# A second staging tile for moved queries, transfers spread over the pairs of heads, and inverse sums spread by ScalarE

### What does this kernel compute?

```python
mod = (silu(c) @ wmod).reshape(8, 6, 1, -1)       # sa, ca, ga, sb, cb, gb
h = layernorm(x) * (1 + ca) + sa
fused = h @ w_kv_a                                # query latent 192, key latent 64, rotary key 64
q = (rmsnorm(fused[..., :192]) @ w_qb).reshape(b, s, 16, 128 + 64)
kv = (rmsnorm(fused[..., 192:256]) @ w_kvb).reshape(b, s, 16, 128 + 128)
# rotary embedding on the last 64 of q and on the rotary key
probs = softmax(where(causal, q_full @ k_full.T / sqrt(192), -1e30))
x = x + ga * ((probs @ v).reshape(b, s, 16 * 128) @ w_o)
h = layernorm(x) * (1 + cb) + sb
x = x + gb * (routed_experts(h) + shared_expert(h))
```

### What does the change do?

`qstage` becomes two tiles, used by even and odd pairs; `latent_high` of pair p waits for the landing of pair p-2 in place of p-1. To make room `h2T` shares the tile of `hT`, and `chosen` that of `ohs`. On the SyncE queue the other transfers (input, stores of rows and batch, gates, modulation) are issued one after each pair's move; the loop now turns between the moves of pairs 4 and 5, and the last turn stands outside of it. `widen` moves from GpSimd to ScalarE, where it stands between the last exponentials of a step and the first copy of its probabilities. On GpSimd `shared` moves behind the rotary part of pair 3.

```diff
-        h2T = sb("h2T", [P, 2, S])
+        h2T = hT
-        qstage = sb("qstage", [P, 4, S], F32R)
+        qstage = [sb(f"qstage{k}", [P, 4, S], F32R) for k in range(2)]
...
-            for p in range(3):
-                move_query(0, p, p < 2)
-            gate_rows(0)
-            with sp.Fori(0, B - 1) as b:
-                n = b + 1
-                sp.wait_ge(h1_ready, n)
-                sp.wait_ge(res_ready, n)
+            def load_x(n):
+                wait_alone(sp, h1_ready, n)
+                wait_alone(sp, res_ready, n)
                 sp.dma_start(x_in[:], rows(xr, n)).then_inc(x_landed, 16)
-                for p in range(3, NPAIR):
+
+            def batch(b, n, more):
+                for p in range(5, NPAIR):
                     move_query(b, p)
+                    if p == 5:
+                        gate_rows(b)
                 for p in range(2):
                     move_query(n, p)
                 store_rows(b)
                 move_query(n, 2)
+                if more:
+                    load_x(n + 1)
+                move_query(n, 3)
                 store_batch(b)
+                move_query(n, 4)
                 load_modb(n)
-                gate_rows(n)
...
-            def query_rotary(g, w=None):
+            def query_rotary(g, slot):
                 wait_alone(pool, turned_ready, g + 1)
                 pool.tensor_tensor(qr[:, 0, :], qr[:, 0, :], qr[:, 1, :], ALU.add).then_inc(rope_ready, 1)
-                if w is not None:
-                    widen(w)
...
                 if not fresh:
-                    act.wait_ge(q_landed[(p + 1) % 2], landed(b, p - 1) if p else landed(b - 1, NPAIR - 1))
-                act.activation(qstage[:, 0, :], PS[:, LATBANK, :], ACT.Copy).then_inc(lath_ready, 1)
+                    act.wait_ge(q_landed[p % 2], landed(b, p - 2) if p >= 2 else landed(b - 1, p + NPAIR - 2))
+                act.activation(qstage[p % 2][:, 0, :], PS[:, LATBANK, :], ACT.Copy).then_inc(lath_ready, 1)
...
+            def widen(g):
+                act.wait_ge(inv_ready, g + 1)
+                act.activation(wide[:].rearrange("p (t h d) -> p h t d", t=NT, h=2),
+                               prec[:].rearrange("p (h t) -> p h t", h=2).unsqueeze(3).to_broadcast(
+                                   [P, 2, NT, KL]), ACT.Copy).then_inc(wide_ready, 1)
...
                 exps(g, (5, 6, 7))
+                widen(g)
                 group_out(g, 0)
                 group_out(g, 1)
```

More of the change, by code:

```diff
@@ L172, in adaln_block @@
         qr = sb("qr", [P, 2, S])
-        qstage = sb("qstage", [P, 4, S], F32R)
+        qstage = [sb(f"qstage{k}", [P, 4, S], F32R) for k in range(2)]
         qT = [sb(f"qT{k}", [P, 2, 2, S], F32R) for k in range(2)]
-        ql1t = qstage[:, 3, :]
+        ql1t = qstage[1][:, 3, :]
         probs = sb("probs", [P, sum(UW)])
@@ L209, in adaln_block @@
         taken = sb("taken", [P, NT, NE])
-        chosen = sb("chosen", [P, NT * TOPK, NE])
+        chosen = ohs[:].rearrange("p t k e -> p (t k) e")
         seatk = sb("seatk", [P, NT * TOPK])
@@ L439, in store_rows @@
             def store_rows(b):
-                sp.wait_ge(h2_ready, b + 1)
+                wait_alone(sp, h2_ready, b + 1)
                 sp.dma_start(rows(h2_dram, b)[:, :, 0:H], h2[:]).then_inc(h2_out, 16)
             def move(p, hl, lo, head, frm, n):
-                src = qstage[frm:frm + n, 2 * hl:2 * hl + 2, :].bitcast(F32)
+                src = qstage[p % 2][frm:frm + n, 2 * hl:2 * hl + 2, :].bitcast(F32)
                 sp.dma_start(qT[p % 2][lo:lo + n, :, head, :].bitcast(F32), src).then_inc(q_landed[p % 2], 16)
@@ L460, in store_batch @@
             def store_batch(b):
-                sp.wait_ge(base_ready, b + 2)
+                wait_alone(sp, base_ready, b + 2)
                 sp.dma_start(rows(outr, b), base[:]).then_inc(base_out, 16)
@@ L483, in _ @@
                 move_query(n, 2)
+                if more:
+                    load_x(n + 1)
+                move_query(n, 3)
                 store_batch(b)
+                move_query(n, 4)
                 load_modb(n)
-                gate_rows(n)
-            for p in range(3, NPAIR):
+            for p in range(5):
+                move_query(0, p, p < 2)
+                if p == 2:
+                    load_x(1)
+            with sp.Fori(0, B - 2) as b:
+                batch(b, b + 1, True)
+            batch(B - 2, LAST, False)
+            for p in range(5, NPAIR):
                 move_query(LAST, p)
+            gate_rows(LAST)
             sp.wait_ge(scattered, LAST * NT * TOPK * 16)
@@ L548, in roots_post @@
                 root(rstd2[:, 3:], mv2[:, 3:, 1], LN_EPS, eps2, rs2_ready, 2 * b + 1)
[L550 to L554, removed]
-            def query_rotary(g, w=None):
+            def query_rotary(g, slot):
                 wait_alone(pool, turned_ready, g + 1)
                 pool.tensor_tensor(qr[:, 0, :], qr[:, 0, :], qr[:, 1, :], ALU.add).then_inc(rope_ready, 1)
-                if w is not None:
-                    widen(w)
                 wait_alone(pool, peh_ready, g + 1)
-                pool.tensor_tensor(qstage[:, 3, :], qr[:, 0, :], qstage[:, 2, :].bitcast(F32),
+                pool.tensor_tensor(qstage[slot][:, 3, :], qr[:, 0, :], qstage[slot][:, 2, :].bitcast(F32),
                                    ALU.subtract).then_inc(pel_ready, 1)
@@ L629, in between @@
                 roots_post(b)
-                query_rotary(n * NPAIR)
+                query_rotary(n * NPAIR, 0)
                 rows_scaled(b)
-                query_rotary(n * NPAIR + 1)
+                query_rotary(n * NPAIR + 1, 1)
                 rows_shifted(b, n)
                 counts(b, False)
-                query_rotary(n * NPAIR + 2, n * NPAIR)
-                shared(b)
+                query_rotary(n * NPAIR + 2, 0)
                 for p in range(1, NPAIR - 2):
-                    query_rotary(n * NPAIR + p + 2, n * NPAIR + p)
+                    query_rotary(n * NPAIR + p + 2, p % 2)
+                    if p == 1:
+                        shared(b)
                     scatter(b, p)
@@ L641, in between @@
                     root_h1(n + 1)
-                widen(n * NPAIR + NPAIR - 2)
-                widen(n * NPAIR + NPAIR - 1)
                 pool.wait_ge(scattered, n * NT * TOPK * 16)
@@ L647, in _ @@
             for p in range(NPAIR):
-                query_rotary(p, p - 2 if p >= 2 else None)
+                query_rotary(p, p % 2)
             root_h1(1)
-            widen(NPAIR - 2)
-            widen(NPAIR - 1)
             with pool.Fori(0, B - 2) as b:
@@ L1125, in latent_high @@
                 if not fresh:
-                    act.wait_ge(q_landed[(p + 1) % 2], landed(b, p - 1) if p else landed(b - 1, NPAIR - 1))
-                act.activation(qstage[:, 0, :], PS[:, LATBANK, :], ACT.Copy).then_inc(lath_ready, 1)
+                    act.wait_ge(q_landed[p % 2], landed(b, p - 2) if p >= 2 else landed(b - 1, p + NPAIR - 2))
+                act.activation(qstage[p % 2][:, 0, :], PS[:, LATBANK, :], ACT.Copy).then_inc(lath_ready, 1)
             def rotary_high(b, p):
                 act.wait_ge(rope_ready, b * NPAIR + p + 1)
-                act.activation(qstage[:, 2, :], qr[:, 0, :], ACT.Copy).then_inc(peh_ready, 1)
+                act.activation(qstage[p % 2][:, 2, :], qr[:, 0, :], ACT.Copy).then_inc(peh_ready, 1)
             def exps(g, units):
@@ L1250, in middle @@
                 if pre:
-                    latent_high(n, 1)
+                    latent_high(n, 1, not post)
                     rotary_high(n, 1)
@@ L1375, in q_rope, with q_low @@
                 return [first, lambda: swapped(0, KL), lambda: swapped(KL, 0).then_inc(turned_ready, 1)]
-            def q_low(g):
+            def q_low(g, slot):
                 dve.wait_ge(lath_ready, g + 1)
-                dve.tensor_tensor(qstage[:, 1, :], PS[:, LATBANK, :], qstage[:, 0, :].bitcast(F32),
+                dve.tensor_tensor(qstage[slot][:, 1, :], PS[:, LATBANK, :], qstage[slot][:, 0, :].bitcast(F32),
                                   ALU.subtract).then_inc(latl_ready, 1)
@@ L1434, in step @@
                 if rope:
-                    q_low(g + 2)
+                    q_low(g + 2, p % 2)
                 if more and p in (NPAIR - 4, NPAIR - 3):
@@ L1486, in last_seats @@
                 ch.step(dve.tensor_scalar(taken[:], rank, 1.0, None, ALU.add))
-                ch.step(dve.tensor_tensor(chosen[:].rearrange("p (t k) e -> p t k e", k=TOPK), oh[:],
+                ch.step(dve.tensor_tensor(chosen.rearrange("p (t k) e -> p t k e", k=TOPK), oh[:],
                                           taken[:].unsqueeze(2).to_broadcast([P, NT, TOPK, NE]), ALU.mult))
-                ch.step(dve.tensor_reduce(seatk[:], chosen[:], AX.X, ALU.add))
+                ch.step(dve.tensor_reduce(seatk[:], chosen, AX.X, ALU.add))
                 for t in range(NT):
@@ L1628, in middle @@
                         part()
```

(4 more changed lines are left out.)

### What does the profiler show before the change?

One profiled execution on the slowest core, in us unless ns is written; L12 is line 12 of the kernel. 1 busy time (PEld: TensorE's weight loads), 2 busy tenths in 40 slices (PEclk: granted clock), 3 DMA queues, 4 the chain that ended last, 5 costly groups with the idle time before them and its releaser, 6 DMA issues.

```text
span 1272.0 us, 23491 instructions
## 1 busy us (share of the span) xinstructions
PE 1141.7 (90%) x6444; PEld 865.9 (68%) x6444; DVE 781.3 (61%) x2404; ACT 624.8 (49%) x1840; POOL 479.5 (38%) x524
## 2 busy tenths in 40 slices
PE   5698998999989998999989998999989999898693
PEld 3576776777667766777667766777667767776462
DVE  3566656665766567665767567665767568664541
ACT  2256634665356634655356534555356535563120
POOL 1222115450445324450445324450445325442364
PEclk8799999999999999999989999999989999999897
DMA  9352205540353205440353105340353205530793
GB/s 303 94 131 67 68 5 141 105 100 1 82 134 86 47 17 138 95 99 1 83 133 90 43 18 137 94 99 1 83 133 87 46 17 137 96 83 1 211 248 40
DMA packets 87555, 114.34 MB, mean 90 GB/s; under 512 B 16346, under 2 KB 51096, under 8 KB 87456
## 3 DMA queue, kind: packets, MB, share of 16 engines
q1 hardware_dynamic: 68416, 98.56, 32.0%
q0 software_dynamic: 7168, 6.20, 2.5%
q10 hardware_dynamic: 11872, 8.65, 2.5%
HBM read 35.56 MB, written 15.11 MB: 40 GB/s over the span
## 4 chain that ended last, share of the span: by engine, by line
PE 39%; DVE 13%; issue 12%; DMA 11%; SPq 10%; ACT 8%; POOL 4%; ACTq 2%; DVEq 1%; POOLq 0%
DMA qT<-qstage 9%; SPq L445 9%; PE PS L805 6%; PE PS L784 4%; ACT probs L1136 4%; PE PS L963 3%; PE PS L942 3%; PE PS L934 3%; PE PS L763 2%; PE PS L765 2%; PE PS L764 2%; DVE pT L1401 2%; PE PS L913 2%; PE PS L915 2%; POOL tab_dram L621 1%
## 5 line engine op out<-in xcount | busy, mean ns | idle before, releaser
L1136 ACT ACTIVATE probs<-probs,nmax 128x512 f32<-128x512 f32 (+3 forms) x512 | 282.8, 554 | 195.6 <-DVE nmax L1387 192.8
L1387 DVE CUSTOM_DVE_ANT_0 probs<-PS,cmask 128x512 f32<-128x512 f32 (+3 forms) x512 | 231.0, 488 | 119.6 <-PE PS L765 92.2
L763 PE MATMUL PS<-kTh,qT 128*128 128x512 f32 (+3 forms) x512 | 182.2, 356 | 27.0 <-DVE nmax L1387 21.8
L784 PE MATMUL PS<-ident,probs 128*128 128x128 f32 x1280 | 167.0, 278 | 26.9 <-ACT pT L1145 16.5
L784 PEld LDWEIGHTS PS<-ident,probs 128*128 128x128 f32 x1280 | 139.3, 141 | 49.6 <-ACT pT L1145 22.9
L559 POOL TENSOR_TENSOR qr<-qr 128x512 f32<-128x512 f32 x64 | 81.5, 1274 | 236.1 <-DVE qr L1373 235.9
L764 PE MATMUL PS<-kTl,qT 128*128 128x512 f32 (+3 forms) x512 | 167.4, 327 | 0.0
L765 PE MATMUL PS<-kTh,qT 128*128 128x512 f32 (+3 forms) x512 | 167.3, 327 | 0.0
L805 PE MATMUL PS<-pT,kmat 128*64 128x512 f32 (+3 forms) x1024 | 162.4, 462 | 0.3 <-issue 0.3
L1145 ACT ACTIVATE pT<-PS 128x384 f32<-128x384 f32 (+3 forms) x320 | 124.3, 449 | 42.0 <-PE PS L784 42.0
L763 PEld LDWEIGHTS PS<-kTh,qT 128*128 128x128 f32 x512 | 98.5, 192 | 47.4 <-DVE nmax L1387 24.0
(11 more groups left out here) (254 smaller groups left out, 1867.9 us busy)
## 6 DMA issues: line engine op xcount, KB each, us to landing
qT<-qstage SPq DMA_DIRECT2D x128, 256.0 KB, 3.5
qT<-qstage SPq DMA_DIRECT2D x256, 128.0 KB, 3.5
x_in<-in_x SPq DMA_DIRECT2D x8, 512.0 KB, 11.9
modb<-mod_dram SPq DMA_DIRECT2D x8, 512.0 KB, 5.6
h_dram<-mod_dram SPq DMA_DIRECT2D x8, 512.0 KB, 11.6
h_dram<-h SPq DMA_DIRECT2D x8, 512.0 KB, 3.4
out<-base SPq DMA_DIRECT2D x8, 512.0 KB, 4.2
pT<-in_wo SPq DMA_DIRECT2D x1, 2048.0 KB, 11.3
```

Source lines behind the costliest of these rows:

```text
L763: pe.matmul(PS[:, bank, 0:n], qh, kTh[:, 0:n], start=True, stop=False)
L784: mm = pe.transpose(PS[:, bank, col:col + P], probs[:, UO[u] + j * P:UO[u] + (j + 1) * P], ident[:])
L1136: act.activation(probs[:, UO[u]:UO[u] + UW[u]], probs[:, UO[u]:UO[u] + UW[u]], ACT.Exp, scale=-1.0, bias=nmax[:, u:u + 1], accum_out=psums ...
L1387: dve.tensor_tensor_reduce(out=probs[:, UO[u]:UO[u] + UW[u]], in0=PS[:, SBANK[u], 0:UW[u]], in1=cmask[:, S - UW[u]:S], scale=-1.0, scalar= ...
```

### How fast was the old version?

| | |
|---|---|
| time, median of 3 | 1278.34 us (1276.54 to 1278.9) |
| profiled execution: its time, its span | 1274.24 us, 1272.0 us |
| busy: TensorE, VectorE, ScalarE, GpSimd | 1141.7, 781.3, 624.8, 479.5 us |
| one step, 531.40 to 543.60 us: length, TensorE, VectorE, ScalarE, GpSimd busy | 12.20, 11.50, 8.00, 7.85, 6.03 us |
| granted TensorE clock there | 1.00 |
| VectorE idle at the turn of the batch (before 648.28 us), ended by "issue" | 4.11 us |
| transfers issued in it: `out`, `modb`, `h_dram`, `x_in` | 644.54, 645.24, 645.93, 647.41 us |

### What happened to the run time?

Change in run time: -3.4%.

| | before | after |
|---|---|---|
| time, median of the runs on the same chips | 1277.44 us (1274.54 to 1278.9) | 1233.84 us (1230.35 to 1234.26) |
| profiled execution: its time, its span | 1274.24, 1272.0 us | 1234.26, 1232.0 us |

The ratio is 0.9655 (95% interval 0.963 to 0.9681): the kernel is 43.6 us faster, more than forecast.

The account below looks back on a forecast made before the run. The prediction took TensorE to set the pace, stopping mainly for ScalarE. Waits removed, 18.7 to 28 us, less about 5 us lost, gave 14 to 23 us won, taken as 18: 1260 us, range 1246 to 1272 us.

Parts of the forecast that it names:

- TensorE sets the pace: Steps over pairs of heads: TensorE bounds them, about 12.2 us a pair, 11.5 us of them busy, stopping mainly for ScalarE.
- the waits of TensorE in pairs 1 to 5: Pairs 1 to 5: a second staging tile readies ScalarE some 3 us earlier, removing TensorE's waits; 18.7 to 28 us won.
- The loss by the spread of the sums on ScalarE: Pair 6, without a latent copy: the spread adds 0.61 us straight to the path, 8 times, 4.9 us lost.
- The spread transfers: Other transfers, issued apart: should move the end little; largest effect perhaps on VectorE's 4.1 us stall; counted for nothing.
- The strongest way to the other side: ScalarE's spread waits for VectorE's reciprocal: nothing won, pairs 0, 6, 7 lose 15 us, 1293 us; slower given 0.06.

### Why was the prediction wrong?

The forecast was 1260 us in a range from 1246 to 1272 us; the kernel took 1233.84 us. The direction was right, and so was its source: the second staging tile frees ScalarE from the landing of the pair before. The size was wrong, and so was the reading behind it, that TensorE sets the pace. A step below is the time of one pair of heads, eight to a batch, cut at VectorE's reciprocals.

**Main cause.** With one staging tile, ScalarE's copy of a query, the exponentials, the probability copies, VectorE's low part, the six transfers and their landing formed a closed ring, one turn of which took 12.02 us (latent copies at 534.95 and 546.97 us), while TensorE needs 11.17 us a step. The second tile opens it. With the two tiles alone (and the tiles shared to make room for them), all else as before, the kernel took 1236.54 us, 38.3 us less than the kernel before. With all of the change but the old wait, two tiles included, it took 1288.25 us, so that nothing was left of the gain; the spread of the sums on ScalarE then stood in the ring too, which turned in 12.80 us. The page of the kernel before hinted at the ring: 21% of the chain that ended last lay in the transfers and their issuing, and 39% on TensorE.

**The term that was mis-sized: the waits of TensorE in pairs 1 to 5, taken as 18.7 to 28 us.** The prediction said that TensorE sets the pace, read the 16.5 and 2.2 us that it was shown to wait for ScalarE, and set the 0.7 us of idle time of one step as an upper bound. The two tiles alone gave 38.3 us. By the traces before and after, steps 3 to 5 gave 23.3 us together and step 2 gave 28.7 us, for two reasons.

- Steps 3 to 5 fell from about 12.1 to 11.17 us each, by more than TensorE's shown idle time of 0.7 us. In a step before, TensorE was shown busy for 11.50 us; the same matmuls took 11.17 us, at the same granted clock of 1.00, once nothing held them up. So a third of a microsecond of what was shown as busy was no work. The recorded length of a matmul reaches over the start of the next (before, 0.39 us long and 0.23 us apart at 540.48 and 540.71 us), so a start that comes late need not show as idle time. The page of the profile says of its own records that the ends of matmuls are modelled. The Trainium skill says so too, in "Perfetto Trace Analysis", section "Tensor Engine Instruction (MATMUL, LD_WEIGHTS)": the end of a TensorE instruction is estimated from its size; this case agrees, with 11.50 against 11.17 us. The distance between two latent copies, which the trace gave without a model, would have been the right length to compare.
- Step 2 was taken for a step like the others. It gave 28.7 us, 3.6 us a batch on average, and 24.2 us with the two tiles alone. In the middle batches it stands behind VectorE's stall at the turn. There TensorE had been idle for 3.63 us, and its granted clock, 1.00 (2.4 GHz) before, was 0.61 from 507 to 509 us and 0.54 from 509 to 511 us on the mean, with 0.50 (1.2 GHz) from 507.5 to 509.5 us. The first probability copy came 4.47 us behind the latent copy, where it came 1.96 us behind it in the step of pair 3, and the ring took that in and turned once in 15.04 us (latent copies at 507.59 and 522.63 us). After the change TensorE was idle for 2.39 us there, its clock fell too (0.50 from 491 to 493 us), and the probability copy came as late (4.42 us), but the next latent copy no longer waited for the transfers behind it: the two latent copies lie 11.94 us apart (490.27 and 502.21 us). In the first and last batch the other transfers stood right ahead of pair 3's, and ScalarE waited up to 6.8 us for them.

**The loss by the spread of the sums on ScalarE, forecast at 0.61 us in pair 6, 8 times, 4.9 us.** Its place held, and its sum by luck: with the spread on GpSimd again and all else of the change kept, the step behind pair 6 took 10.39 in place of 11.19 us, 0.80 us and not 0.61, in six batches and not eight, 4.8 us, and the kernel took 1227.64 us. On the kernel with the two tiles, the old order of transfers and the early sum on GpSimd, the spread on ScalarE cost 9.2 us (1245.7 against 1236.54 us), by the traces about half of it in step 7 and half in steps 1 and 2; why it was more there was not tested. In the steps of pairs 3 to 5 the spread does fit into the time that ScalarE won: they took 11.17 us with it on either engine.

**The spread transfers, counted for nothing.** Alone they gave 5.4 us (1269.57 us), where the prediction said little. They gave it mostly in step 2 of the first and last batch and not at VectorE's stall, which stayed at 4.2 us with them alone.

**What the prediction did not see.** The move of GpSimd's sum for the output, one line of the diff, shortened step 1 by 0.7 to 0.8 us in six batches. On top of the two tiles, with the sums spread by GpSimd, this move and the new order together gave 8.9 us (1236.54 to 1227.64 us), 6.7 us of them in step 1; what each gave in the whole time was not measured apart. With the 38.3 us of the two tiles, and less the 5 to 6 us that the spread on ScalarE costs, that is the measured gain but for some 2 us. The move also depends on the order: with the sum late and the order old, the kernel took 1344.28 us, since the store of the sum held up the queue ahead of pair 3's moves (TensorE waited up to 14.6 us for them); with the sum early again, 1245.7 us.

**The strongest way to the other side**, no gain because VectorE's reciprocal holds the spread, did not come: in the step of pair 3 ScalarE waits 0.63 us for it, and TensorE waits for none of the copies there.

What stays open: the part after the last attention step took 4.0 us longer in the profiled execution after (125.7 against 121.7 us). It lay between 122.5 and 124.6 us in the other kernels run, and its cause was not tested. Nor was the cause of VectorE's stall at the turn of the batch, 3.6 to 4.2 us in all eight kernels.

### What carries over to other kernels?

Before summing the idle time of the engine that looks busiest, look for a ring: take one repeated instruction that waits for a transfer, measure its distance from turn to turn, and compare that with the bare work of the busiest engine. Here the second buffer gave that difference in each of the steps of pairs 3 to 5, more than the rows of idle time showed. Where one queue carries transfers that wait for different producers, moving a producer is a change to everything behind its store in that queue. An engine that has won slack in some steps is no free place for new work in the others.

### What did the runs show of the hardware that I had not expected?

A short VectorE instruction at the turn of the batch is held up by GpSimd. In the kernel before it took 0.95 us for 64 elements a partition, on the mean of its seven times, the row in the groups by line:

```profile
L1534 DVE TENSOR_TENSOR slot_e<-slot_e,over 128x64 f32<-128x64 f32 x7 | 6.6, 950 | 0.2
```

and after the change a quarter of that:

```profile
L1542 DVE TENSOR_TENSOR slot_e<-slot_e,over 128x64 f32<-128x64 f32 x7 | 1.6, 224 | 0.2
```

The timeline of the kernel before shows both engines:

```profile
498.10 2.40 POOL L607 TENSOR_TENSOR base<-tmp,x 128x1024 f32<-128x1024 f32 x1
...
499.63 0.96 DVE L1534 TENSOR_TENSOR slot_e<-slot_e,over 128x64 f32<-128x64 f32 x1
```

VectorE's instruction ends at 500.59 us, with GpSimd's at 500.50 us; two VectorE instructions that read a matmul bank, at 499.24 and 499.38 us, had run beside it in 0.22 and 0.21 us. In all four kernels with the sum early it took 0.95 to 1.27 us on the mean, in all four with the sum late 0.22 us, and step 1 followed: 15.6 to 15.9 us with it early, 14.6 to 15.0 us with it late, in the batches behind a turn. Two of them, with two tiles, the old order of transfers and the spread on ScalarE, differ in the sum's place alone: 1.27 and 0.22 us for the instruction, 15.9 and 14.9 us for the step. The Trainium skill gives a rule for it, in "SBUF — State Buffer", section "Who interferes with whom": a VectorE instruction with two inputs in SBUF and a GpSimd instruction that reads SBUF use one read port in turn. These rows agree with it.

Six transfers of one query (1 MB on all) took SyncE 0.6 to 1.0 us each to issue, and the last landed 3.27 us after its issue began (the chain of the kernel before, 538.94 to 546.88 us), so 8 us from the start of VectorE's last write to the release of the tile, in a kernel whose step is 11 us.
